# Activation tables loaded by hand around the Mamba layers of a decoder layer, and a Newton step on the inverse root

**Trace summary.** How to read it: one execution, slowest core, us unless ns; L and a number is a source line. 1 busy time by engine, 2 the same in 40 slices (tenths; PEclk the granted TensorE clock), 3 DMA queues, 4 the chain that set the end, 5 groups by cost and what they waited for, 6 DMA issues and landing times.

```text
span 3162.9 us, 48836 instructions
## 1 busy us (share of the span) xinstructions
PE 2702.4 (85%) x16702; PEld 2127.8 (67%) x16703; DVE 2055.0 (65%) x2907; ACT 2042.6 (65%) x3700; POOL 1837.6 (58%) x1920
## 2 busy tenths in 40 slices
PE   4888888988888988888988888899899689999985
PEld 2566666766666766666766666566566689899984
DVE  2888899898899888899898897254444600001007
ACT  4889889989889989889989886133133123333334
POOL 2698798898788898798898797110110022222225
PEclk8899999999999999999999999899999689999998
DMA  3011111111111111111111111110110122321214
GB/s 94 28 34 41 38 44 41 41 54 41 51 44 41 38 46 40 38 44 41 41 54 41 51 44 41 60 53 1 53 41 1 55 70 82 134 83 55 79 55 156
DMA packets 118609, 165.45 MB, mean 52 GB/s; under 512 B 13674, under 2 KB 78442, under 8 KB 118418
## 3 DMA queue, kind: packets, MB, share of 16 engines
q1 hardware_dynamic: 96690, 124.63, 12.7%
q10 hardware_dynamic: 14864, 19.61, 1.8%
q0 software_dynamic: 6864, 18.75, 1.8%
HBM read 127.04 MB, written 26.48 MB: 49 GB/s over the span
## 4 chain that ended last, share of the span: by engine, by line
PE 45%; POOL 23%; DVE 13%; issue 11%; ACT 7%; DMA 1%; SPq 1%; DVEq 0%; POOLq 0%; ACTq 0%
POOL arena L800 17%; PE psD L1188 13%; PE psD L1525 8%; DVE arena L1738 6%; PE psD L1308 4%; POOL arena L784 4%; PE psA L1325 3%; PE psA L1188 2%; PE psD L1402 2%; POOL arena L772 2%; PE psD L1423 2%; ACT arena L1009 2%; PE psD L1265 1%; PE psD L1248 1%; PE psD L1275 1%
## 5 line engine op out<-in xcount | busy, mean ns | idle before, releaser
L800 POOL TENSOR_TENSOR arena<-arena 128x512 f32<-128x512 f32 x1024 | 1127.6, 1123 | 10.5 <-POOL carry L796 0.2
L1308 PE MATMUL psD<-ident,arena 128*128 128x128 f32 x4096 | 653.0, 283 | 226.9 <-DVE arena L1738 207.6
L1308 PEld LDWEIGHTS psD<-ident,arena 128*128 128x128 f32 x4096 | 468.5, 143 | 547.2 <-DVE arena L1738 277.0
L1009 ACT ACTIVATE arena<-arena,negA 128x512 f32<-128x512 f32 x1024 | 713.2, 713 | 2.5 <-DVE arena L1738 1.8
L1738 DVE TENSOR_TENSOR_SCAN arena<-arena,carry,psD 128x512 f32<-128x512 f32 x512 | 634.8, 1267 | 50.5 <-PE psA L1325 45.3
L1738 DVE TENSOR_TENSOR_SCAN arena<-arena,psD 128x512 f32<-128x512 f32 x512 | 605.3, 1207 | 75.1 <-PE psA L1325 63.1
L1325 PE MATMUL psA<-ident,arena 128*128 128x128 f32 x4096 | 625.6, 276 | 12.3 <-POOL arena L800 12.0
L999 ACT ACTIVATE arena<-arena,bc 128x512 f32<-128x512 f32 x640 | 456.7, 714 | 126.8 <-PE psD L1308 126.5
L1325 PEld LDWEIGHTS psA<-ident,arena 128*128 128x128 f32 x4096 | 485.0, 143 | 24.7 <-POOL arena L800 24.3
L1188 PE MATMUL psD<-arena 128*128 128x128 f32 (+3 forms) x2808 | 423.0, 305 | 44.5 <-POOL strip L746 31.5
L1188 PEld LDWEIGHTS psD<-arena 128*128 128x128 f32 (+1 forms) x2808 | 377.7, 193 | 92.8 <-issue 67.0
(11 more groups left out here) (238 smaller groups left out, 3555.7 us busy)
## 6 DMA issues: line engine op xcount, KB each, us to landing
arena<-c_dram SPq DMA_DIRECT2D x256, 256.0 KB, 3.2
arena<-in_W ACTq DMA_DIRECT2D x16, 1024.0 KB, 6.3
write_w_sb<-write_w_sb SPq DMA_DIRECT2D x72, 128.0 KB, 2.0
arena<-in_x SPq DMA_DIRECT2D x8, 1024.0 KB, 7.2
arena<-ys_dram SPq DMA_DIRECT2D x16, 512.0 KB, 4.9
arena<-x_dram SPq DMA_DIRECT2D x7, 1024.0 KB, 6.1
x_dram<-arena SPq DMA_DIRECT2D x8, 512.0 KB, 3.0
o_dram<-arena SPq DMA_DIRECT2D x32, 128.0 KB, 1.7
```

The lines of the kernel that those rows point to most:

```text
L800: pool.tensor_tensor(h_ring[:, c % H_SLOTS, :], h_ring[:, c % H_SLOTS, :], c_rows[:, v % C_SLOTS, :], ALU.mult).then_inc(c_weighed, 1)
L1009: act.activation(da_ring[:, c % DA_SLOTS, :], dt[:, i % 2, f, :], ACT.Exp, scale=negA[:, f, n:n + 1]).then_inc(da_ready, 1)
L1308: mm = pe.transpose(psD[:, c % FILL_BANKS, j * P:(j + 1) * P], g[:, (c // KI) % 2, j, c % KI * P:(c % KI + 1) * P], ident[:, :])
```

**Timings so far.**

- median of 3 runs: 3191.38 us (3170.05 to 3194.74)
- the profiled execution's own time: 3164.69 us, span 3162.9 us
- busy PE, PEld, DVE, ACT, POOL: 85%, 67%, 65%, 65%, 58% of the span
- the Mamba pipeline: from about 80 to 1970 us
- chain that ended last, by engine: PE 45%, POOL 23%, DVE 13%, issue 11%, ACT 7%

**Computes.**

```python
def rmsnorm(x, w, eps=1e-05):
    return x * jax.lax.rsqrt(jnp.mean(x * x, axis=-1, keepdims=True) + eps) * w

def mamba_block(x, in_w, in_b, conv_w, conv_b, xp_w, dt_w, dt_b, A_log, D_ssm, out_w, out_b):
    xz = x @ in_w.T + in_b
    xm, res = jnp.split(xz, 2, axis=-1)
    xc = jax.lax.conv_general_dilated(...)          # causal, 4 taps, per channel
    xm = jax.nn.silu(xc.transpose(0, 2, 1) + conv_b)
    x_dbl = xm @ xp_w.T
    delta = jax.nn.softplus(x_dbl[..., :DT_RANK] @ dt_w.T + dt_b)
    ...
    A = -jnp.exp(A_log)
    def step(h, ins):
        d_t, B_t, C_t, u_t = ins
        dA = jnp.exp(d_t[:, :, None] * A)
        h = h * dA + (d_t * u_t)[:, :, None] * B_t[:, None, :]
        y = jnp.einsum('bds,bs->bd', h, C_t)
        return (h, y)
    ...
    y = ys.transpose(1, 0, 2) + xm * D_ssm
    y = y * jax.nn.silu(res)
    return y @ out_w.T + out_b

# attention part
out1 = mb(rmsnorm(x, norm1_w)); x1 = x + out1
out2 = mb(rmsnorm(x1, norm2_w)); out2 = memory_attend(out2, ...)
return x1 + out2
# whole layer
x = _layernorm(x + _L0_attn_ref(x, ...))
x = _layernorm(x + _L0_xattn_ref(x, ctx_768, ...))    # 16 heads, softmax
x = _layernorm(x + _L0_ffn_ref(x, ...))               # top 2 of 8 experts, exact gelu, layer norm
```

**Change tried.** The automatic table loads are replaced by ones written by hand. A set that holds both Exp and Ln is loaded once ahead of the Mamba layers, and again behind each group of four Silu activations, ahead of which the Silu set is loaded. In cross-attention the Sqrt set is loaded ahead of each root and the Exp set behind it; the Gelu set and the Sqrt set are loaded once for experts and final norm. The inverse root of the norm, which is exp(-0.5 ln(m)), gets one Newton step y*(1.5 - 0.5*m*y*y) of five 128x4 operations on GpSimd, each but the second waiting for the one before it, ahead of the operations that use it. The squares of the next item wait for that step, since they overwrite its input.

```diff
--- before.py
+++ after.py
@@ -150,6 +150,7 @@
         mask_ones = sb("mask_ones", [1, P], BF16)
         mean_sq = sb("mean_sq", [P, JT])
         inv_rms = sb("inv_rms", [P, 2, JT])
+        half_sq, error = sb("half_sq", [P, JT]), sb("error", [P, JT])
         rt = sb("rt", [P, TT])
         rs = sb("rs", [P, TT])
         stats = sb("stats", [P, TT, 6])
@@ -315,6 +316,7 @@
         squares = sem("squares")
         root = sem("root")
         inverse = sem("inverse")
+        refine = sem("refine")
         inv_std = sem("inv_std")
         normed = sem("normed")
         tap0_ready = sem("tap0_ready")
@@ -760,6 +762,15 @@
                 if i >= 3:
                     pool.wait_ge(bg_full, filled("mo", i - 3, JT - 1))
                 pool.wait_ge(inverse, 2 * (i + 1))
+                pool.tensor_scalar(half_sq[:, :], mean_sq[:, :], -0.5 / D, -0.5 * EPS, ALU.mult, ALU.add).then_inc(refine, 1)
+                pool.tensor_tensor(error[:, :], inv_rms[:, 1, :], inv_rms[:, 1, :], ALU.mult).then_inc(refine, 1)
+                pool.wait_ge(refine, 5 * i + 2)
+                pool.tensor_tensor(error[:, :], error[:, :], half_sq[:, :], ALU.mult).then_inc(refine, 1)
+                pool.wait_ge(refine, 5 * i + 3)
+                pool.tensor_scalar(error[:, :], error[:, :], 1.5, 1.0, ALU.add, ALU.mult).then_inc(refine, 1)
+                pool.wait_ge(refine, 5 * i + 4)
+                pool.tensor_tensor(inv_rms[:, 1, :], inv_rms[:, 1, :], error[:, :], ALU.mult).then_inc(refine, 1)
+                pool.wait_ge(refine, 5 * (i + 1))
                 for j in range(JT):
                     pool.tensor_scalar(xn[:, j, :], xin[:, u, h * JT + j, :],
                                        inv_rms[:, 1, j:j + 1], 1.0, ALU.mult, ALU.mult).then_inc(normed, 1)
@@ -882,6 +893,11 @@
 
         @block.scalar
         def _(act):
+            EXP, EXP_LN, SILU, SQRT, GELU = ("exp_and_others", "natural_log_exp_and_others", "silu_and_others",
+                                             "sqrt_and_others", "gelu_and_others")
+
+            def table(name):
+                act.preload_act_table_set(name)
 
             for dst, src in loads[1::2]:
                 act.dma_start(dst, src).then_inc(w_loaded, 16)
@@ -889,6 +905,7 @@
             act.wait_ge(eps_ready, 3)
             act.wait_ge(w_loaded, LOADED)
 
+            table(EXP_LN)
             act.activation(lng[:, 1:2], lng[:, 0:1], ACT.Abs).then_inc(act_setup, 1)
             act.activation(alog_sb[:, :, :], alog_sb[:, :, :], ACT.Exp).then_inc(act_setup, 1)
             act.wait_ge(act_setup, 2)
@@ -911,8 +928,10 @@
                           dst[:, k, shift + half * HALF:shift + (half + 1) * HALF], **kw)
 
             def root_of(dst, src, scale, ready, eps=0):
+                table(SQRT)
                 act.wait_ge(*ready)
                 act.activation(dst, src, ACT.Sqrt, scale=scale, bias=eps_sb[:, eps:eps + 1]).then_inc(root, 1)
+                table(EXP)
 
 
             def bg_drain(name, i, j, dst, func=ACT.Copy, rows=P, **kw):
@@ -924,6 +943,8 @@
                 if j == 0:
                     act.wait_ge(x_loaded[u], 16 * (g0 + 1))
                     act.wait_ge(dt_ready, KI * max(i - 1, 0))
+                    if i > 0:
+                        act.wait_ge(refine, 5 * i)
                 if m == 1:
                     act.wait_ge(bg_by_dve, taken("mo", i - 4, j))
                 act.activation(unused[:, j, :], xin[:, u, h * JT + j, :], ACT.Square, accum_out=mean_sq[:, j:j + 1])\
@@ -954,14 +975,18 @@
                                scale=conv_w_sb[:, f, TAPS - 1:TAPS], bias=tap_bias[:, f:f + 1]).then_inc(tap0_ready, 1)
 
             def silu_conv(i):
+                table(SILU)
                 for f in range(KI):
                     act.wait_ge(conv_step, (i * KI + f + 1) * TAPS)
                     act.activation(xm[:, f, :], xm[:, f, :], ACT.Silu).then_inc(xm_ready, 1)
+                table(EXP_LN)
 
             def silu_gate(i):
                 act.wait_ge(bg_by_act, taken("gate", i, KI - 1))
+                table(SILU)
                 for f in range(KI):
                     act.activation(gate[:, f, :], gate[:, f, :], ACT.Silu).then_inc(gate_ready, 1)
+                table(EXP_LN)
 
             def decline(i, f):
                 n = i * KI + f
@@ -1112,6 +1137,7 @@
                     act.activation(hidT[:, k, :], psD[:, n, k % 4 * P:(k % 4 + 1) * P], ACT.Gelu, bias=b1T[:, k, bass.ds(e, 1)])\
                        .then_inc(gelu_ready, 1)
 
+            table(GELU)
             act.wait_ge(b1_turned, KD)
             act.sem_inc(gelu_ready, KH)
             tile_turned(0)
```

**After the run.** The kernel now needs 0.72% more time.

| | before | changed kernel |
|---|---|---|
| median | 3187.43 us (3166.22 to 3194.74, 16 runs) | 3207.34 us (3199.24 to 3213.45, 16 runs) |
| ratio | | 1.0072, 95% interval 1.0055 to 1.0089 |
| ACT busy / POOL busy (profiled) | 2042.6 / 1837.6 us | 1970.6 / 1852.4 us |

The change made the kernel slower, by 20 us between the medians and by 0.7% in the ratio, which is one of means. The kernel before ran at two levels, 17 of its 54 runs in all comparisons between 3165.71 and 3175.97 us and 37 between 3184.59 and 3195.40 us, and its profile is of the lower one, while no other kernel here has runs more than 16 us apart. The table loads did go, 59 of 142. These are ScalarE's groups of the changed kernel from 0 to 2400 us (busy, mean ns, idle before); all loads written by hand stand at the line of their helper, and take the place of the groups in the earlier trace rows.

A forecast was written before the change was run, and what follows sets the result against it. No engine was taken to bound the Mamba pipeline alone; four engines hand the limit to one another. 3191 less 33 for removed loads plus 8 for the Newton step gave 3166 us, with 3130 to 3200 held 8 times in 10.

The forecast's parts named there:

- The case that was named as the strongest way to be wrong: Where GpSimd is in front, the Newton step's 1.5 us and delayed rows count fully, loads were covered: about 3210 us.
- that loads would go, and how many: Around the Mamba norm's and softplus's logarithms, some 62 table loads go, 80 us of ScalarE; the four Silu loads stay.
- that a third to a half of that would be time: In the Mamba pipeline, other engines within 3% of ScalarE take up the limit, leaving 25 to 40 us off.
- to take two loads in the chain of waits for time saved: Around the norm's logarithm, both table loads were said to stand in the chain, 1.28 us each.
- the six decays made ahead: Around the softplus's logarithm, six decays made ahead were said to cover a part of the loads.
- Around the softplus's logarithm: There the chain was said to run through GpSimd and VectorE instead of the loads, with decays covering a part.
- the size of the step: Five small dependent GpSimd operations per Mamba item, estimated with semaphores at 1.5 us an item, 24 us in all.
- its share: Of the Newton step's 24 us on GpSimd, perhaps a third was said to count, 8 us.
- nothing in cross-attention and experts: There the loads were said to stand in ScalarE's idle time before and after, so nothing changes.

**Why the prediction was wrong.**

The forecast was 3166 us, 25 us faster than the first median of before; measured were 3207.34 us against 3187.43 us, a ratio of 1.0072 (1.0055 to 1.0089). The case that was named as the strongest way to be wrong, 3210 us, is what happened.

**The main cause.** The Newton step, five small dependent operations on GpSimd ahead of the normalisation, costs 24 us, all of the loss and a little that the loads give back: with it taken out and the hand-loaded tables kept, the kernel took 3183.18 us, ratio 1.0000 to the kernel before. Added alone to the kernel before, it made 3215.47 us of 3186.31. It counts because GpSimd has no wait for 25 us behind that place in an item. The same five operations behind the normalisation cost the same (3206.14 us), so it is GpSimd's time and not the delay of the rows; put into a place where GpSimd waited 3.7 us for TensorE they cost next to nothing (3188.48 us, ratio 1.0011, 0.9984 to 1.0038).

**Right: that loads would go, and how many.** About 62 loads of 1.28 us, 80 us of ScalarE, were forecast to go, and ScalarE's busy time fell by 72 us, from 2042.6 to 1970.6 us, with 59 loads fewer in the whole kernel.

**Wrong: that a third to a half of that would be time.** 25 to 40 us off were forecast; the loads were worth 3 us without the Newton step, inside the interval of that comparison, and 8 us with it. What the traces show of it lies ahead of the pipeline, where its first regular item began 5 us earlier. The step that failed was to take two loads in the chain of waits for time saved. In the kernel before, the chain passed through both loads around the norm's logarithm (1016.05 and 1017.66 us), but it was not the only way through that stretch. GpSimd's rows beside them, in the kernel before:

```profile
1017.19 0.83 POOL L784 TENSOR_SCALAR arena<-arena,bc 128x512 f32<-128x512 f32 x1 [0.90 <-PE psD L1308]
...
1023.25 0.69 POOL L784 TENSOR_SCALAR arena<-arena,bc 128x512 f32<-128x512 f32 x1 [1.01 <-PE psD L1308]
```

The loads fell between 1016.05 and 1018.94 us. With them gone, the waits of GpSimd at the same two places are 0.89 and 1.01 us, unchanged. The chain itself, in the kernel before and then in the one with hand loads and no Newton step, from the same scan on VectorE to the same activation on ScalarE:

```profile
1010.04 1.28 DVE arena L1738
...
1046.05 0.72 ACT arena L999
```

```profile
1007.54 1.27 DVE arena L1754
...
1018.67 1.21 DVE arena L1754
...
1043.57 0.73 ACT arena L1013
```

With the loads it runs over ScalarE from 1012.99 to 1027.58 us, and the stretch is 36.01 us long. Without them it runs over VectorE's scans and TensorE's transposes nearly throughout, and the stretch is 36.03 us long. A second path of the same length stood beside the loads, so their removal moved the chain and not its end, and the period of an item stayed at 117.39 us. How far the six decays made ahead share in that was not tried by changing their number. Around the softplus's logarithm the prediction did see that the chain ran elsewhere, and still gave those loads a value. That all loads of ScalarE are worthless does not follow: with the loads around Silu, which the change keeps, made twice, the kernel took 3254.20 us, 71 us more, 1.1 us for each added load. The chain passes through the Silu loads in the kernel before too, at 1065.32 and 1068.83 us of the same item, but as the norm's loads show, that doesn't tell what their removal would give.

**Right: the size of the step. Wrong: its share.** 1.5 us an item, 24 us of GpSimd, were estimated. In the item shown the trace has 2.31 us, less 0.87 us by which the normalisation behind became shorter (2.71 to 1.84 us), 1.44 us net; over the 16 items it is 1.92 less 0.44 us, 1.48 us net. That the estimate fits so well is in part luck: it knew neither of the slow operations nor of the shorter normalisation. But only a third of it, 8 us, was counted, and no row was given for that share. All of it counted: 16 times 1.48 us is 24 us, and 24 us were measured. The 210.7 us that GpSimd of the kernel before waits for TensorE between 400 and 1900 us lie elsewhere in the item. In one item of the changed kernel it worked without a wait from 1030.31 us to 1061.50 us, with the step at 1032.15 us, and its next wait for TensorE was 2.03 us, as long as before, since TensorE had been held up by GpSimd in its turn: TensorE's waits for weighed states ahead of the sums rose from 12.3 us in the kernel before and 16.9 us in the one without the step to 33.2 us. So each item came later by what was added.

**Not refuted: nothing in cross-attention and experts.** With the Newton step and the compiler's loads, cross-attention took 431.1 us from its first root to its last, and 431.1 us with hand loads and no Newton step, at a granted clock of 0.91 and 0.92. One point is open. The profile of the kernel before, of an execution of 3164.69 us, has 417.4 us there, at 0.96. The kernel before took less than 3176 us in 17 of 54 runs, the one with hand loads and no Newton step in none of 12, and the runs don't show whether the loads by hand have a part in that.

**What to carry to other kernels.**

In a software pipeline whose engines are all busy alike, no average gives the worth of a change: take the timeline of the engine that is touched, at the turn where the instruction stands, and look for its next wait. If there is none for many instructions, an added microsecond counts in full; if the engine is ahead of the others by a ring of buffers, or another path of the same length runs beside it, a removed one can count for nothing, even where the chain of waits passes through it. Work that must be added goes ahead of a long wait of its engine, and savings are to be looked for where their engine alone is in front. Here that points to the Silu activations, where added loads cost nearly their full time; whether removed ones give it back was not tried.

**What the runs showed of the hardware.**

A 128x4 operation on GpSimd takes 0.19 to 0.20 us, and one that waits for the one before starts 0.28 us behind it. But two of the five took 0.64 and 0.65 us in the item shown, and 0.20 us with the same operands when they stood behind the normalisation. In the first place VectorE ran 128x512 tensor-tensor operations on SBUF beside them, as its timeline of the changed kernel shows:

```profile
1032.34 0.67 DVE L1750 TENSOR_TENSOR arena<-arena 128x512 f32<-128x512 f32 x1
1033.04 0.69 DVE L1754 TENSOR_TENSOR arena<-arena 128x512 f32<-128x512 f32 x1
```

The small operations end within 0.1 us of these (1033.06 and 1033.80 against 1033.01 and 1033.73). So it is in 9 of the 16 items of the changed kernel, where the two took 0.51 to 0.68 us, each time beside such an operation with both inputs in SBUF; in the other seven, beside scans and small operations, they took 0.20 us. The normalisation in the kernel before shows the same, 0.5 to 0.92 us in the 17 of 64 beside such operations and 0.47 to 0.49 us in the others. Both kinds of GpSimd instruction are held up there, the tensor-tensor operation and the normalisation, so the Newton step took over a delay that the normalisation had paid. The Trainium skill, GPSIMD Engine Reference, section Key points, says that GpSimd shares its SBUF interfaces with VectorE and contends with its instructions that have two SBUF inputs. By that rule, the trace agrees: 0.65 us beside them, 0.20 us without. That these two instructions of VectorE are the cause was not tried by moving them.

A table load took 1283 ns, and the chain of the kernel with doubled loads has them 1.28 us apart; 64 of them cost 71 us, 1.1 us each, where ScalarE is in front. The Trainium skill, ScalarE: Activation LUTs, section What ACT_TABLE_LOAD costs, gives 1283 ns and about 1380 ns of draining for each switch. Its first figure is that of the trace. The second was not seen here: in the kernel before a load at 1016.05 us follows decays that ended at 1016.03 us, and the logarithm starts at 1017.35 us, so the measurement decides for 1.3 us a switch.
